# Gated experts: gate and up products from the second chunk on as three passes of float16 parts

### Which function is being tuned?

```python
# L0_ffn: 8 experts of width 176, 2 chosen per token, and one shared expert of width 352
router = xf @ Wg
top_logits, idx = jax.lax.top_k(router, K)
probs = jax.nn.softmax(top_logits, axis=-1)
w = jnp.zeros((n, E), x.dtype).at[jnp.arange(n)[:, None], idx].add(probs)
h = jax.nn.silu(jnp.einsum('tc,ech->eth', xf, W1)) * jnp.einsum('tc,ech->eth', xf, W2)
y = jnp.einsum('eth,ehc,te->tc', h, W3, w)
hs = jax.nn.silu(xf @ Ws1) * (xf @ Ws2)
y = y + hs @ Ws3
# L1_ffn: 16 experts of width 64, 4 chosen per token by grouped scores, and a shared expert of width 128
scores = jax.nn.sigmoid(x2d @ router_weight.T)          # ... then the grouped choice of 4
g = jnp.einsum('th,eih->tei', x, gate_w)
u = jnp.einsum('th,eih->tei', x, up_w)
h = jax.nn.silu(g) * u
yo = jnp.einsum('tei,ehi->teh', h, down_w)
routed = jnp.einsum('te,teh->th', combine, yo)
# the chain
x = x + L0_ffn(layernorm(x)); ...; x = x + L0_ffn(layernorm(x)); ...
x = x + L1_ffn(layernorm(x)); ...; x = x + L1_ffn(layernorm(x)); ...
```

### Which lines change?

For the chunks after the first, the gate and the up product are each made by three matmuls of float16 operands that accumulate in one PSUM bank: high part by high part, high part of the weights by the rest of the inputs, rest of the weights by the high part of the inputs. The normalized inputs are scaled by 4096 as they are written, and GpSimd splits chunks 1 to 3 into two float16 parts in every call. The weights are scaled by their largest absolute value; this is done in the first call with each set of weights, and the parts are kept for the second call. For it VectorE reduces both matrices (1792 columns each, or 1152) along the row, TensorE turns and spreads the maximum, VectorE makes the scales, ScalarE writes the high parts and GpSimd the rests. ScalarE and VectorE take the scale out again in the SiLU and in the product. The first chunk and all down products stay float32.

```diff
         dve.wait_ge(self.rstd_ready, c + 1)
-        nc.vector.tensor_tensor(fixed(g.normed, c), self.centre[c], self.rstd[:, c, :], ALU.mult).then_inc(self.normed, 1)
+        if self.raised:
+            nc.vector.scalar_tensor_tensor(out=fixed(g.normed, c), in0=self.centre[c], scalar=self.raised, in1=self.rstd[:, c, :],
+                                           op0=ALU.mult, op1=ALU.mult).then_inc(self.normed, 1)
+        else:
+            nc.vector.tensor_tensor(fixed(g.normed, c), self.centre[c], self.rstd[:, c, :], ALU.mult).then_inc(self.normed, 1)
...
+    TURN_MOST_AT, TOP_AT, SPREAD_MOST_AT, SCALE_AT, CUT_AT = 3, 1, 4, 2, (5, 6, 9)
+    WEIGHTS_EARLY = False
...
+    TURN_MOST_AT, TOP_AT, SPREAD_MOST_AT, SCALE_AT, CUT_AT = 2, 0, 3, 1, (3, 4, 6)
+    WEIGHTS_EARLY = True
...
+    X_RAISED = 2.0 ** 12
+    CUT_FROM, SOON, PARTS_RING = EACH, 4, 6
+    COLS = w["down"].shape[1]
+    cut, scale = g.cut[router.pack], g.cut_scale[router.pack]
+    most, inverse, raising, lowering, both_scale, out_scale = (scale[:, k:k + 1] for k in range(6))
+    W_RAISED, H_RAISED, SMALLEST = 2.0 ** 14, 0.5, 1e-9
+    MATRICES = 2
+    makes_cuts = router.pack not in g.cuts_made
+    g.cuts_made.add(router.pack)
+
+    def cut_of(part, matrix, m):
+
+        return cut[:, part, matrix * COLS + m * P:matrix * COLS + (m + 1) * P]
...
+                    if i >= CUT_FROM:
+                        if i % EACH == 0:
+                            pe.wait_ge(x_cut, c)
+                        if makes_cuts and i == CUT_FROM:
+                            pe.wait_ge(lo_made, 1)
+                        three_products(bank[i % 2 * 2], 0, m, c).then_inc(gate_ready, 1)
+                        pe.wait_ge(product_done, i - 1)
+                        if makes_cuts and i == CUT_FROM:
+                            pe.wait_ge(lo_made, 2)
+                        three_products(bank[i % 2 * 2 + 1], 1, m, c).then_inc(up_ready, 1)
+                        return
                     nc.tensor.matmul(bank[i % 2 * 2], w["gate"][:, m * P:(m + 1) * P], fixed(g.normed, c),
                                      start=True, stop=True).then_inc(gate_ready, 1)
                     if i >= 2:
                         pe.wait_ge(product_done, i - 1)
                     nc.tensor.matmul(bank[i % 2 * 2 + 1], w["up"][:, m * P:(m + 1) * P], fixed(g.normed, c),
                                      start=True, stop=True).then_inc(up_ready, 1)
+
+                def three_products(home, matrix, m, c):
+
+                    nc.tensor.matmul(home, cut_of(0, matrix, m), fixed(x_parts[:, 0, :], c), start=True, stop=False)
+                    nc.tensor.matmul(home, cut_of(0, matrix, m), fixed(x_parts[:, 1, :], c), start=False, stop=False)
+                    return nc.tensor.matmul(home, cut_of(1, matrix, m), fixed(x_parts[:, 0, :], c), start=False, stop=True)
+
+                def turn_most():
+                    pe.wait_ge(most_kept, 1)
+                    pe.wait_ge(score_kept, 1)
+                    nc.tensor.matmul(LOGITS[0:1, CHUNK - P:CHUNK], most, g.ident, start=True, stop=True).then_inc(most_turned, 1)
+
+                def spread_most():
+                    pe.wait_ge(top_kept, 1)
+                    nc.tensor.matmul(LOGITS[:, CHUNK - P - 1:CHUNK - P], g.ones_row, top[:, :], start=True, stop=True).then_inc(most_spread, 1)
 
                 def down(i):
...
+                    if makes_cuts and i == router.TURN_MOST_AT:
+                        turn_most()
+                    if makes_cuts and i == router.SPREAD_MOST_AT:
+                        spread_most()
...
+                def make_hi(matrix):
+
+                    if matrix == 0:
+                        act.wait_ge(scales_ready, 1)
+                    nc.scalar.activation(cut[:, 0, matrix * COLS:(matrix + 1) * COLS], w[("gate", "up", "down")[matrix]], ACT.Copy,
+                                         scale=raising).then_inc(hi_made, 1)
...
-                    nc.scalar.activation(gate[:, i % 2, :], bank[i % 2 * 2], ACT.Silu).then_inc(gated, 1)
+                    nc.scalar.activation(gate[:, i % 2, :], bank[i % 2 * 2], ACT.Silu,
+                                         scale=inverse if i >= CUT_FROM else 1.0 / X_RAISED).then_inc(gated, 1)
+                    if makes_cuts and i in router.CUT_AT[0:2]:
+                        make_hi(router.CUT_AT.index(i))
...
+                def cut_inputs(c):
+
+                    pool.wait_ge(norm.normed, c + 1)
+                    nc.gpsimd.tensor_copy(fixed(x_parts[:, 0, :], c), fixed(g.normed, c)).then_inc(x1_kept, 1)
+                    pool.wait_ge(x1_kept, c)
+                    nc.gpsimd.tensor_tensor(fixed(x_parts[:, 1, :], c), fixed(g.normed, c), fixed(x_parts[:, 0, :], c), ALU.subtract).then_inc(x_cut, 1)
+
+                def make_lo(matrix):
+
+                    kind = ("gate", "up", "down")[matrix]
+                    if matrix == 0:
+                        pool.wait_ge(scales_ready, 1)
+                    else:
+                        pool.wait_ge(lo_made, matrix)
+                    nc.gpsimd.tensor_scalar(left[:, 0:COLS], w[kind], raising, None, ALU.mult).then_inc(raised, 1)
+                    pool.wait_ge(raised, matrix + 1)
+                    pool.wait_ge(hi_made, matrix + 1)
+                    here = slice(matrix * COLS, (matrix + 1) * COLS)
+                    nc.gpsimd.tensor_tensor(cut[:, 1, here], left[:, 0:COLS], cut[:, 0, here], ALU.subtract).then_inc(lo_made, 1)
+
                 nc.gpsimd.memset(weights[:], 0.0).then_inc(cleared, 1)
+                cut_inputs(1)
+                if makes_cuts:
+                    make_lo(0)
+                    make_lo(1)
+                cut_inputs(2)
+                cut_inputs(3)
...
-                    nc.vector.tensor_tensor(hid[:, i % RING, :], gate[:, i % 2, :], bank[i % 2 * 2 + 1],
-                                            ALU.mult).then_inc(product_done, 1)
+                    nc.vector.scalar_tensor_tensor(out=hid[:, i % RING, :], in0=bank[i % 2 * 2 + 1],
+                                                   scalar=inverse if i >= CUT_FROM else 1.0 / X_RAISED,
+                                                   in1=gate[:, i % 2, :], op0=ALU.mult, op1=ALU.mult).then_inc(product_done, 1)
+                    if makes_cuts and i == router.TOP_AT:
+                        dve.wait_ge(most_turned, 1)
+                        nc.vector.tensor_reduce(top[:, :], LOGITS[0:1, CHUNK - P:CHUNK], AX.X, ALU.max).then_inc(top_kept, 1)
+                    if makes_cuts and i == router.SCALE_AT:
+                        make_scales()
...
+                def find_most(matrix):
+
+                    if matrix == 0:
+                        dve.wait_ge(g.loaded[router.pack], 16)
+                    nc.vector.tensor_reduce(found[:, matrix:matrix + 1], w[("gate", "up", "down")[matrix]], AX.X, ALU.max,
+                                            apply_absolute_value=True).then_inc(found_most, 1)
+
+                def keep_most():
+
+                    dve.wait_ge(found_most, MATRICES)
+                    nc.vector.tensor_reduce(most, found[:, 0:MATRICES], AX.X, ALU.max).then_inc(most_kept, 1)
+
+                def make_scales():
+
+                    dve.wait_ge(most_spread, 1)
+                    nc.vector.tensor_scalar(most, LOGITS[:, CHUNK - P - 1:CHUNK - P], SMALLEST, None, ALU.max).then_inc(scaled, 1)
+                    dve.wait_ge(scaled, 1)
+                    nc.vector.reciprocal(lowering, most).then_inc(scaled, 1)
+                    nc.vector.tensor_scalar(inverse, most, 1.0 / (W_RAISED * X_RAISED), None, ALU.mult)
+                    dve.wait_ge(scaled, 2)
+                    nc.vector.tensor_scalar(raising, lowering, W_RAISED, None, ALU.mult).then_inc(scales_ready, 1)
...
+                if makes_cuts and router.WEIGHTS_EARLY:
+                    for matrix in range(MATRICES):
+                        find_most(matrix)
+                    keep_most()
...
+                if makes_cuts and not router.WEIGHTS_EARLY:
+                    find_most(0)
                 product(0)
+                if makes_cuts and not router.WEIGHTS_EARLY:
+                    for matrix in range(1, MATRICES):
+                        find_most(matrix)
+                    keep_most()
                 dve.wait_ge(score_kept, 1)
```

More of the change, by code:

```diff
@@ L81, with __init__ @@
     SEMAPHORES = "n_centred n_squared n_var n_logged n_rstd n_normed"
-    def __init__(self, g, sems, centre, var, sq, rstd, arrived=None):
-        self.g, self.centre, self.var, self.sq, self.rstd, self.arrived = g, centre, var, sq, rstd, arrived
+    def __init__(self, g, sems, centre, var, sq, rstd, arrived=None, raised=None):
+        self.g, self.centre, self.var, self.sq, self.rstd, self.arrived, self.raised = g, centre, var, sq, rstd, arrived, raised
         self.centred, self.squared, self.var_ready, self.logged, self.rstd_ready, self.normed = sems
@@ L807, in gated_experts @@
```

(24 more changed lines are left out.)

### What did one profiled run look like?

How to read it: one execution, slowest core, us unless ns; L and a number is a source line. 1 busy time by engine, 2 the same in 40 slices (tenths; PEclk the granted TensorE clock), 3 DMA queues, 4 the chain that set the end, 5 groups by cost and what they waited for, 6 DMA issues and landing times. The chain is left out here.

```text
span 3235.3 us, 58361 instructions
## 1 busy us (share of the span) xinstructions
PE 2950.3 (91%) x22601; PEld 1693.8 (52%) x22601; DVE 2151.3 (66%) x4823; ACT 1626.8 (50%) x3321; POOL 1081.0 (33%) x504
## 2 busy tenths in 40 slices
PE   7898899999899999998977998888889889988998
PEld 3333344444799999743434544444454344564547
DVE  6776634545777777666569887877870559936991
ACT  3545542432433333426266777776753557725762
POOL 1111100000300000000078887777850209922990
PEclk8999999999655555699988999999999899999999
DMA  5343332022000000030342222222311101250224
GB/s 156 94 111 90 89 108 83 9 78 76 20 4 4 4 4 4 2 108 1 117 163 84 86 93 83 85 83 73 102 37 47 55 1 71 99 195 0 91 100 186
DMA packets 113492, 234.32 MB, mean 72 GB/s; under 512 B 13760, under 2 KB 50752, under 8 KB 104768
## 3 DMA queue, kind: packets, MB, share of 16 engines
q1 hardware_dynamic: 113216, 230.59, 22.5%
HBM read 185.71 MB, written 44.83 MB: 71 GB/s over the span
## 5 line engine op out<-in xcount | busy, mean ns | idle before, releaser
L2548 DVE TENSOR_TENSOR_SCAN s_hh<-psum,s_dbu 128x512 f32<-128x512 f32 x384 | 447.4, 1207 | 74.3 <-ACT psum L2160 74.2
L1272 PE MATMUL psum<-h_ring,h_parts 128*128 128x4 f16 x12264 | 478.3, 168 | 0.7 <-DVE h_ring L1415 0.6
L2418 POOL TENSOR_TENSOR s_dbu<-s_du,s_bb 128x1024 f32<-128x1024 f32 x191 | 448.1, 2368 | 63.4 <-DVE s_hh L2548 52.6
L1272 PEld LDWEIGHTS psum<-h_ring,h_parts 128*128 128x128 f16 x12264 | 430.4, 106 | 48.0 <-DVE h_ring L1415 0.9
L1334 ACT ACTIVATE h_now<-psum 128x16 f32<-128x16 f32 x1024 | 188.4, 184 | 324.3 <-PE psum L1272 317.8
L2160 ACT ACTIVATE psum<-s_delta,s_decay 128x512 f32<-128x512 f32 x384 | 256.6, 685 | 107.0 <-DVE s_hh L2548 104.8
L2052 PEld LDWEIGHTS psum<-w_c,s_term 128*128 128x128 f32 x1536 | 198.0, 149 | 133.9 <-issue 114.8
L911 DVE TENSOR_TENSOR f_hid<-f_gate,psum 128x512 f32<-128x512 f32 x184 | 126.6, 688 | 207.1 <-PE psum L837 201.2
L902 POOL MEMSET r_weights<- 128x512 f32 x4 | 2.1, 525 | 781.5 <-POOLq L1224 512.0
L1415 DVE TENSOR_SCALAR h_ring<-h_now 128x16 f16<-128x16 f32 x1024 | 179.7, 175 | 116.5 <-ACT h_now L1334 4.5
L898 ACT ACTIVATE f_gate<-psum 128x512 f32<-128x512 f32 x184 | 109.7, 597 | 283.9 <-PE psum L833 283.8
(11 more groups left out here) (543 smaller groups left out, 6053.8 us busy)
## 6 DMA issues: line engine op xcount, KB each, us to landing
s_bb<-s_wide SPq DMA_DIRECT2D x192, 256.0 KB, 3.5
x_spill<-x_flip SPq DMA_DIRECT2D x28, 1024.0 KB, 3.8
f_share<-f_wide SPq DMA_DIRECT2D x208, 128.0 KB, 3.0
s_cc<-s_wide SPq DMA_DIRECT2D x60, 256.0 KB, 3.4
a_ks<-a_spread SPq DMA_DIRECT2D x96, 128.0 KB, 3.3
a_qs<-a_spread SPq DMA_DIRECT2D x96, 128.0 KB, 3.8
x_spare<-x_spill SPq DMA_DIRECT2D x4, 2048.0 KB, 7.6
x_raw<-x_spill SPq DMA_DIRECT2D x4, 2048.0 KB, 7.9
```

Of the source, the lines that this page charges most:

```text
L1272: mm = nc.tensor.matmul(here[:, cols], parts[:, part, GROUP * grp + p, :], ring[:, (i - 1) % RING, grp, cut, cols], start=False, stop=True ...
L2418: nc.gpsimd.tensor_tensor(dbu[:, s % D_RING], du[:, t % 2], both(bb[:, s % B_RING, :]), ALU.mult).then_inc(dbu_ready, 1)
L2548: nc.vector.tensor_tensor_scan(hh[:, s % 4, half, :], DECAYS[i % 3], dbu[:, s % D_RING, half, :], 0.0, ALU.mult, ALU.add).then_inc(scan_do ...
```

### How long did it take before?

| what | before |
| --- | --- |
| median of three runs | 3247.38 us |
| the profiled execution: its own time | 3237.04 us |
| the profiled execution: span | 3235.3 us |
| TensorE (PE) busy | 2950.3 us, 91% |
| VectorE (DVE) busy | 2151.3 us, 66% |
| ScalarE (ACT) busy | 1626.8 us, 50% |
| GpSimd (POOL) busy | 1081.0 us, 33% |
| mean granted TensorE clock | 0.892 |
| first and last gate product, first set of weights | 434.6 us, 789.6 us |
| first and last gate product, second set of weights | 1359.2 us, 1590.2 us |
| steady stretch 485 to 505 us: PE, DVE, ACT busy | 20.00, 9.11, 4.78 us of 20 |
| the same stretch: granted clock, share of the DMA engines | 1.00, 0.30 |

### Faster or slower?

New time over old: 0.9844, so faster.

The changed kernel takes 3195.24 us (median of four runs, 3191.07 to 3196.91); the kernel before, over four runs, 3242.78 us (3238.14 to 3250.82). The ratio is 0.9844 with a 95% interval of 0.9827 to 0.9860, so the change makes the kernel faster by 47.5 us by the medians. The forecast was 3204 us, 43 us less than the 3247 us of the first three runs of the kernel before, with a range of 3182 to 3232.

A forecast was written before the change was run, and what follows sets the result against it. The prediction took TensorE to bound the experts' steady stretch. Saving 55 us, less 4 for the router's chain and 8 for the preparation, gave 43 us: 3247 becomes 3204 us, 8 times in 10 between 3182 and 3232.

The forecast's parts named there:

- The gain: Steady expert tiles: three 16-bit passes take 0.66 us instead of 0.86 per product, saving 55 us over 276 products.
- The bound: Steady expert tiles after the change: TensorE stays the bound, at 2.18 us a tile.
- The predicted work of VectorE: Expert tiles: product and weighing at 0.69 us each keep VectorE at about 1.4 us a tile.
- The way to the slower side: Split products: unhidden weight loads make a product 0.96 us, total about 3287 us; slower by over 0.5% had chance 0.07.
- The router's chain: Calls with the second weights: tiles 9 to 16 can't run far ahead of it, costing 2 us a call, 4 in all.
- The preparation: Each set's first call: finding, spreading and applying the scale between the first tiles exposes some 4 us, 8 together.
- The sweeps of VectorE for the maximum: First call with each set of weights: one sweep over a matrix takes about 2.4 us.
- that step: GpSimd's splitting should end before chunk 1 starts; no cost was given for it.

### Why was the prediction right in its sum, and where its terms were off?

**The gain.** The prediction was that TensorE bounds the steady experts and that three float16 passes of 0.22 us replace a float32 product of 0.86 us, worth 55 us over 276 products. That is the main cause of the measured outcome, and it is shown: with all of the change kept but the products put back to single float32 matmuls the kernel took 3252.91 us, 9.7 over the kernel before, where the changed kernel takes 3195.24. The pass was slightly mis-sized: it takes 0.215 us, a tile went from 2.575 to 2.153 us, and 138 tiles of 0.42 us are 58 us. From these 58 us the router's chain took back 4.5 and the preparation 8.1, and a higher granted clock in the second calls added 1.7: that leaves 47.1, and the four calls together gained 47.5 us.

**The bound.** That TensorE would still be the bound after the change was right: with one of the three passes left out, that of the inputs' rest, the steady tile fell by two passes (one for the gate, one for the up product) to 1.72 us, with VectorE busy for 69% of a steady stretch. The predicted work of VectorE, 1.4 us a routed tile, came out at 1.43 us (the product 0.75 us instead of 0.69, since it now takes a scale from a tile, and the weighing 0.68).

**The way to the slower side.** The prediction named unhidden weight loads, which would have made a product 0.96 us. They are hidden: three passes take 0.65 us from start to start.

**The router's chain.** The prediction let it hold back 2 us in each call with the second weights. That was the right size for three passes: the eight tiles from the first split gate to the turn of the router's result took 12.91 and 12.22 us, where eight tiles at the free pace of 1.29 take 10.35, so 2.6 and 1.9 us were held back. The prediction's reason, VectorE full of products, did not hold for the kernel before: in the last 6 us of the chain three of the four products there waited 0.70 to 0.94 us for TensorE. When the passes were cut to two the same tiles took 13.29 and 12.62 us, where the free pace is 6.9, and the turn waited 0.84 us for the chain, so this term grows as TensorE gets faster.

**The preparation.** The prediction put 4 us on the first call with each set of weights, 8 together, and said of GpSimd only that it should be done before chunk 1. The sum came out by luck: the two first chunks, which hold the preparation, grew by 8.1 us, but by 1.7 and 6.5, and most of the larger share has a reason that the prediction did not have.

With the first weights the growth stands where TensorE turns and spreads the maximum: from the third gate to the sixth it took 6.63 us instead of 5.15, and 5.16 with the search for the largest weight taken away. The sweeps of VectorE for the maximum, which the prediction put at about 2.4 us a matrix, took 2.0. GpSimd ended there 1.2 us before the first split product, so that step held, though barely.

With the second weights the call as a whole gained only 2.43 us where the second call with them gained 12.94. There GpSimd's sweeps over the weights (2.4 to 3.2 us each) held three of VectorE's small instructions with both operands in SBUF: 1.92 to 2.91 us instead of 0.22, each ending with GpSimd's. They stand in the router's chain, and products and TensorE waited behind them. With GpSimd's sweeps taken away those instructions took 0.21 to 0.23 us, the first chunk 21.64 us instead of 27.17 (20.71 before the change), and the call 5.9 us less; the other 0.9 us of the growth are the search. With the search taken away instead, which moved GpSimd's sweeps to places where they held only one instruction of the chain, the call took 5.35 us less.

The Trainium skill, "SBUF — State Buffer", section "Who interferes with whom", says that an instruction of VectorE with two inputs in SBUF contends with one of GpSimd that reads SBUF, and that one with at most one such input does not, outside the modes that use two ports. The trace agrees: beside the held ones, the product with one operand from PSUM took its usual 0.68 us. Read in time, that would have priced the preparation better: in the kernel before, too, these small instructions stand between the first products of every call.

**The granted clock.** The prediction left it out, and in single calls it moves as much as the preparation: near their start most calls run for some microseconds at half the full clock (1.2 of 2.4 GHz; granted 0.50 from 1516 to 1521 in the profile before), and where and for how long differs from one profiled execution to the next. The second call with the first weights lost 1.65 us by it in its first chunk (33.74 us at a mean clock of 0.90, 32.09 at 0.95 before). The second call with the second weights gained 12.94 us, more than its 27 tiles of 0.42 us (11.3 us) could give: the profile before has a mean clock of 0.77 over 15 us at its start (1511 to 1526), the one after 1.00 (1482 to 1497), and its first chunk fell from 22.37 to 19.02 us, though its products are the same.

### What carries over to other kernels?

Where TensorE bounds a stage with float32 products, price a split into 16-bit parts by starts, not by records: a float32 product of 512 columns took 0.857 us, as much as four passes of 0.215, so three passes gave a quarter of it back. Then price the preparation on the engine that is not the bound but stands in its way: here work handed to the idle GpSimd held VectorE's instructions on two SBUF operands, which TensorE waits for, so that it is better placed where VectorE works from PSUM: with its start moved 10.7 us forward in the call, it held one instruction of the router's chain and the call took 5.35 us less. A stage that waits for a serial chain keeps that wait when its bound gets faster, and gives the less back the faster it gets: eight tiles took 12.9 and 12.2 us with three passes and 13.3 and 12.6 with two. And compare a stage between two profiles only with the granted clock beside it: the same products of one first chunk took 19.02 us at 1.00 and 22.37 at 0.85.

### What did the runs show of the hardware that was not expected?

- A VectorE TENSOR_TENSOR of 64 columns with both operands in SBUF took up to 2.91 us beside a GpSimd instruction of 3.20 us, and 0.22 us alone; SCALAR_TENSOR_TENSOR with an operand in PSUM was not slowed (0.68 us).
- A scale taken from a tile instead of a constant costs 0.09 us in an ACTIVATE of 512 columns (0.687 instead of 0.597 us) and 0.06 us in a SCALAR_TENSOR_TENSOR (0.751 instead of 0.686).
- During the 32 small router products at the start of most calls, and shortly behind them, the granted clock falls to 0.50 (1.2 GHz) for some microseconds, and TensorE's float32 products then take 1.7 to 1.85 us from start to start instead of 0.86: in one kernel's first call the stretch from 440 to 460 us had a mean of 0.91, in another's 0.66, and the same products of its first chunk took 38.79 us instead of 33.84.
